# Sorted context rows as fp16 pairs, turned by the load instead of by TensorE

## The chip, the cores and the metric

The kernel runs on one core of one Trainium2 chip. The metric is the device time of one execution in microseconds; lower is better. A core has TensorE (PE, matrix products, with PEld its weight loads), VectorE (DVE), ScalarE (ACT), GpSimd (POOL) and SyncE (SP, which here only issues DMAs), each with its own instruction stream; they meet at semaphores. SP's DMAs go through one hardware queue (q1 in the profile), POOL's indirect ones through a software queue (q0). Sixteen DMA engines serve both.

## The reference, cut to what matters

A block with three residual parts on x (32 batches of 32 tokens, 512 wide): causal cross attention to a context, a second attention of its own form, and the part that matters here, a feed-forward layer of 8 heads with 8 experts per head, of which each token picks two for its values and two for its output:

```
q, k    = x @ q_w[h], x @ k_w[h]                   # 128 wide
v       = sum over e of gate_v[h, e] * (x @ v_w[h, e])
ctx     = softmax(q k^T / sqrt(128)) v              # one row of 128 per token and head
weighted = ctx[..., None, :] * gate_o[..., None]    # gate_o is zero but for the two picked experts
out     = sum over h, e of weighted @ o_w[h, e]     # 128 -> 512
x       = x + out
```

## The kernel before

All 1,024 tokens lie in 8 tiles of 128. Every large product is made of three fp16 products (high by high, high by low, low by high), since each operand is split into a rounded fp16 part and the fp16 rest. One product of a 128x128 stationary tile with 512 columns is one matmul instruction.

**The heads.** A first stretch (to 286.6 us in the profile) holds everything up to head 0's context; its order is written out in a table. Then come steps 1 to 7, of which 2 to 6 are a loop. Step h does, on PE, the queries and keys of head h (48 matmuls), the values of head h for all experts (16 groups of 12 matmuls, called n = 0 to 15 here, each into one of four PSUM banks), with the scores after n = 1 and half of the context after n = 13, and then the output products of head h-1: 23 tiles of three matmuls. The second half of head h's context comes after output tile 2. Head 7's output is computed densely at the end (192 matmuls).

**The sorting.** For heads 0 to 6 a context row is written twice to a scratch array in DRAM (`rows_dram`, 24 x 128 rows of 128 words), at the places where the rows of its two experts are collected, so that each tile of 128 sorted rows belongs to one expert. ACT copies the context from PSUM to `ctx_rows` in two halves (`take_context`, L950), POOL scatters it with 16 indirect DMAs of 128 rows (`scatter`, L730), SP loads all 23 tiles back (`load_sorted`, L500, a row of 128 words to a partition). The output product needs them turned, with the 128 values over the partitions. So PE turns them, four at a time, behind n = 7 to 12 (`turn_sorted`, L1869: 5 groups of 4 transposes and one of 3, fp32), ACT evicts the high part (`sorted_high`, L956) and DVE the low part (`sorted_low`, L1360) into `rows_hl`, from which `output_tile` reads.

The output tiles are evicted by ACT (L964, three of four) and DVE (L1353, the fourth), stored two at a time by SP (`put_rows`, L514) to a second scratch array, and in the next step gathered back to the tokens by POOL (`gather`, L743, 16 indirect DMAs) and added by DVE (`add_rows`, L1368 and L1370).

**The queues.** Each engine does its work in the order of its stream. POOL's order in step h: gathers of head h-2 for four tiles, `normalise(h)` (L751), the other four, then the scatter of head h in two halves. SP's order in step h: `load_sorted(h-1)`, then the next `v_w` load (L523, which waits until DVE has split the output weights, L1343), the 12 stores of head h-1's output, the next `o_w` load (L536). The sorted load waits for all 16 scatters of its head and for the buffer:

```
                sp.wait_ge(rows_scattered, h * 256 + 256)
                if not is_head(h, 0):
                    sp.wait_ge(rows_turned, h * SG)
```

ACT's order in step h: output weights high (L931), the exponentials, next query and key weights, the six `sorted_high` with the first half of the next value weights (L915) after the third, `take_context(h, 0)`, then the output evictions with `take_context(h, 1)` after tile 2. DVE's order follows PE's: four `take_qk`, 16 `take_values` (L1398, L1400) with small work between them, among it the six `sorted_low`, then its output evictions with the weights' low parts between them.

Of the kernel before, what the change touches and what calls it, by code (L numbers as in the profile page):

```python
# [26 lines left out]
OT = ST - 1  # L27
SG = ST // 4
PUTS = 4
# [157 lines left out]
def ctx_at(h, f):  # L187
    return h * 2 + f


def perceiver_kernel(nc, x, ctx_t, wk, wv, wq, wo, wqkv_t, wout_t, sel_v_t, sel_o_t,
                     qk_t, v_w, o_w, bq, bk, bv, bo, bout, temp, route_scale, out, rows_dram, outs_dram, gate_dram):
    ctx = ExitStack()
    with ctx:
# [61 lines left out]
        def words(region, off, size):  # L256
# [55 lines left out]
               for k in range(PUTS)]  # L312
        ctx_rows = words(r_w, 24 * KB, N).rearrange("p (t d) -> p t d", t=NT)
        ctxT = words(r_w, 24 * KB, N)
# [4 lines left out]
                 for z in range(2)]  # L319
        rows_sorted = words(r_mid, 0, ST * P).rearrange("p (j d) -> p j d", j=ST)  # L320
        rows_hl = [half_view(r_mid, 12 + 6 * z, (ST * P,), "p (n) -> p n") for z in range(2)]
        back = r_qk[:, :].rearrange("p (t s n) -> p t s n", t=NT, s=2)
# [15 lines left out]

        def sortedb(g):
            return psum[ACC + 1 - g % 2]  # L340

# [17 lines left out]
        sel_ready, expert_ready, tiles_ready = sem("sel_ready"), sem("expert_ready"), sem("tiles_ready")  # L359
        rows_turned, rows_hi, rows_lo = sem("rows_turned"), sem("rows_hi"), sem("rows_lo")  # L360
        out_taken = sem("out_taken")
# [13 lines left out]
        turned_zero, turned_ready = sem("turned_zero"), sem("turned_ready")  # L375
        ctx_ready, ctx_free = sem("ctx_ready"), sem("ctx_free")

# [50 lines left out]
        def _(sp):  # L428
# [66 lines left out]
            def load_sorted(h):  # L495

                sp.wait_ge(rows_scattered, h * 256 + 256)
                if not is_head(h, 0):
                    sp.wait_ge(rows_turned, h * SG)
                sp.dma_start(rows_sorted[:, 0:OT, :], rows_dram[0:OT * P, :].rearrange("(j p) d -> p j d", p=P))\  # L500
                    .then_inc(rows_loaded, 16)

# [49 lines left out]
        def _(pool):  # L552
# [165 lines left out]
            def scatter(h, f):  # L718

                if f == 0:  # L720
                    pool.wait_ge(pos_now_ready, h + 1)
                    if is_head(h, 0):
                        pool.wait_ge(rows_cleared, 16 * (ST // NT))
                    else:
                        pool.wait_ge(rows_loaded, h * 16)
                pool.wait_ge(ctx_free, ctx_at(h, f) + 1)
                for t in range(f * TH, (f + 1) * TH):
                    for s in range(2):
                        n = t * 2 + s
                        pool.indirect_dma_start(rows_dram, bass.IndirectOffsetOnAxis(ap=pos_now[:, n:n + 1], axis=0),  # L730
                                                ctx_rows[:, t, :], None).then_inc(rows_scattered, 16)

# [50 lines left out]
        def _(act):  # L783
# [160 lines left out]
            def take_context(h, f):  # L944

                act.wait_ge(ctx_ready, ctx_at(h, f) + 1)
                if is_head(h, FH - 1):
                    act.copy(ctxT[:, f * HALF:(f + 1) * HALF], ctxb(f)[:, :]).then_inc(ctx_free, 1)
                else:
                    act.copy(ctx_rows[:, f * TH:(f + 1) * TH, :].rearrange("p t d -> p (t d)"), ctxb(f)[:, :])\  # L950
                        .then_inc(ctx_free, 1)

            def sorted_high(h, g):
                act.wait_ge(rows_turned, h * SG + (g + 1))
                w = min(D, OT * P - g * D)
                act.activation(rows_hl[0][:, g * D:g * D + w], sortedb(g)[:, 0:w], ACT.Copy, scale=ASCALE)\  # L956
                    .then_inc(rows_hi, 1)

# [14 lines left out]
            def step(h, last=False):  # L973
# [5 lines left out]
                if last:  # L979
                    act.wait_ge(gates_out, 1)  # L980
                    act.copy(gates_turned, sortedb(0)[0:NT * E, 0:P]).then_inc(gates_in, 1)
                else:
                    next_weights(h, 0)
                for g in range(SG):
                    sorted_high(h - 1, g)
                    if g == 2 and not last:
                        next_weights(h, 1)
                    if g == 0 and last:
                        act.wait_ge(acc_ready, acc_at("xv", h, NT - 1) + 1)
                        out_weights_high(h, o_hl_last, 0)  # L990
                take_context(h, 0)
# [40 lines left out]
        def _(dve):  # L1032
# [322 lines left out]

            def sorted_low(h, g):
                dve.wait_ge(rows_hi, h * SG + (g + 1))
                w = min(D, OT * P - g * D)
                cols = slice(g * D, g * D + w)
                dve.scalar_tensor_tensor(out=rows_hl[1][:, cols], in0=sortedb(g)[:, 0:w], scalar=ASCALE,  # L1360
                                         in1=rows_hl[0][:, cols], op0=ALU.mult, op1=ALU.subtract)\
                    .then_inc(rows_lo, 1)

# [85 lines left out]
            def step(h, first=False, last=False):  # L1449

                dve.wait_ge(acc_free, free_at("xv", h - 1, 2 * NT - 1) + 1)
                g = gates[:, :, h * E:(h + 1) * E] if isinstance(h, int) else gates[:, :, bass.ds(h * E, E)]
# [5 lines left out]
                for m in range(4):  # L1458
                    take_qk(h, m)
                    if first and m == 0:  # L1460
                        tile_experts()
                    if first and m == 1:
                        output_gates()
                for n in range(2 * NT):
                    if n % TH == 0 and n < NT:
                        dve.wait_ge(ctx_ready, ctx_at(h - 1, n // TH) + 1)
                    take_values(h, n)
                    if n in (1, 3):
                        out_weights_low(h - 1, o_hl, n // 2)
                    if n == 2:  # L1470
                        head_scores(h)
                    if n == 4:
                        softmax_sums(h)
                    if n == 6:
                        turn_head(h)
                    if n == 7 and not last:
                        place_rows(h)
                    if 8 <= n < 8 + SG:
                        sorted_low(h - 1, n - 8)
                    if not first and n in (8, 11, 14, 15):  # L1480
                        add_rows(h - 2, (8, 11, 14, 15).index(n))
                    if last and n == 9:
                        out_weights_low(h, o_hl_last, 0)
                for i in range(SG):
                    if 4 * i + 3 < OT:
                        take_out(h - 1, 4 * i + 3)
                    if last:
                        if i < 2:
# [20 lines left out]
            def gate_context(t):  # L1509

                dve.wait_ge(ld_gates[t % 4], 16 * (t // 4) + 16)
                if t % TH == 0:
                    dve.wait_ge(ctx_free, ctx_at(FH - 1, t // TH) + 1)
                if t >= 2:
# [56 lines left out]
        def _(pe):  # L1571
# [208 lines left out]
            def turn_gates():  # L1780

                pe.wait_ge(last_gates, 1)
                pe.wait_ge(rows_lo, (FH - 2) * SG - 1)
                pe.transpose(sortedb(0)[0:NT * E, 0:P], gate_last.rearrange("p t e -> p (t e)"), ident[:, :])\
                    .then_inc(gates_out, 1)
# [39 lines left out]
            def head_scores(h):  # L1825
# [4 lines left out]
                else:  # L1830
                    pe.wait_ge(acc_free, free_at("qk", h, 3) + 1)
                    pe.wait_ge(score_free, h)
                    if not is_head(h, 1):
                        pe.wait_ge(rows_lo, h * SG - SG)
                for t in range(NT):
# [19 lines left out]

            def turn_sorted(h, g):

                if g == 0:
                    pe.wait_ge(rows_loaded, h * 16 + 16)
                    if is_head(h, FH - 2):  # L1860
                        pe.wait_ge(gates_in, 1)
                    elif not is_head(h, 0):
                        pe.wait_ge(rows_lo, h * SG - 1)
                elif g == 1:
                    pe.wait_ge(score_free, h + 2)
                else:
                    pe.wait_ge(rows_lo, h * SG + (g - 1))
                for i in range(min(4, OT - 4 * g)):
                    last = pe.transpose(sortedb(g)[:, tile(i)], rows_sorted[:, 4 * g + i, :], ident[:, :])  # L1869
                last.then_inc(rows_turned, 1)  # L1870

            offsets = [pe.alloc_register(f"expert{j}") for j in range(OT)]
# [8 lines left out]
            def output_tile(h, j, off):  # L1881

                begin_head("out", h, j)
                if j % 4 == 0:
                    pe.wait_ge(rows_lo, h * SG + (j // 4 + 1))
                bank = accb(acc_bank("out", j))
# [21 lines left out]
            def step(h):  # L1908
# [3 lines left out]
                for n in range(2 * NT):  # L1912
# [77 lines left out]
```

## Time and profile before

| | |
|---|---|
| median of 3 runs | 843.43 us (841.83 to 845.18) |
| the profiled execution: own time, span | 845.69 us, 843.9 us |
| mean granted clock of TensorE | 0.974 of full speed |
| busy in the span | PE 94%, DVE 72%, POOL 43%, ACT 33% |
| DMA | 147.46 MB, 175 GB/s over the span |

A group line of the profile names the line of the kernel, the engine and the operation, what is written and read, how often, the busy time with the mean duration of one, and the idle time of that engine just before with what ended it. An instruction's duration overlaps that of its neighbour on PE, so the cost of PE work is read from start to start. The steps of the heads run from 286.6 to 798.8 us; a step in the loop takes 72.3 us.

### The profile page before, as it was taken

The page shows a single profiled execution, that of the slowest core. Times are in us where ns is not written, and L with a number is a line of the kernel's source. Part 1 is how long each engine was busy: PE and PEld are TensorE (multiplying, and loading weights), DVE is VectorE, ACT ScalarE, POOL GpSimd, SP SyncE. Part 2 cuts the span into 40 slices and gives each one's busy share as a digit, 9 for nine tenths or more (in the row PEclk, how much of TensorE's full clock was granted, in tenths as well). Part 3 has the DMA queues.
Part 4 walks back from the last instruction along what each step waited for, and adds up shares of the span by engine and source line. Part 5 has one row for each costly group of instructions (what it writes and reads, how often), then busy time and mean ns, then how long its engine had stood idle before and what let it go on. Part 6 is the DMA issues. An engine that isn't in the chain of part 4 may idle for free.

```text
span 843.9 us, 17123 instructions
## 1 busy us (share of the span) xinstructions
PE 796.2 (94%) x6549; PEld 396.8 (47%) x6550; DVE 610.5 (72%) x1194; ACT 281.9 (33%) x384; POOL 362.8 (43%) x395
## 2 busy tenths in 40 slices
PE   6899959868998999999999999999999999999998
PEld 2455544433554444444544544554454455445443
DVE  5733864587896876548777886877778687688886
ACT  5633723532402122431342252233225214231710
POOL 3722472342006360653264376337428535751044
PEclk9999979969999999999999999999999999999999
DMA  9330124000000333597198459719827963984766
GB/s 338 137 151 4 42 62 153 1 2 0 2 2 0 110 103 135 196 352 271 42 343 307 153 212 362 256 56 358 319 96 262 357 211 111 360 282 156 271 194 220
DMA packets 56217, 147.46 MB, mean 175 GB/s; under 512 B 7680, under 2 KB 10816, under 8 KB 54112
## 3 DMA queue, kind: packets, MB, share of 16 engines
q1 hardware_dynamic: 43040, 108.91, 35.9%
q0 software_dynamic: 12544, 36.71, 13.3%
q10 hardware_dynamic: 576, 1.05, 0.3%
q8 instruction: 39, 0.64, 0.3%
q14 instruction: 18, 0.15, 0.1%
HBM read 93.40 MB, written 53.25 MB: 174 GB/s over the span
## 4 chain that ended last, share of the span: by engine, by line
PE 66%; DVE 12%; POOL 7%; DMA 6%; issue 5%; ACT 3%; SPq 1%; POOLq 0%; DVEq 0%; ACTq 0%
PE bank L1576 49%; PE bank L1888 9%; DMA outs_dram<-r_mid 2%; POOL rows_dram L730 2%; POOL r_qk L743 2%; PE bank L1869 2%; PE bank L1853 2%; DVE r_w L1400 1%; DMA bias_cols<-bk 1%; DMA r_mid<-rows_dram 1%; PE bank L1682 1%; DVE xt_split L1095 1%; DMA r_qk<-outs_dram,r_pt 1%; PE bank L1838 1%; ACT r_split L915 1%
## 5 line engine op out<-in xcount | busy, mean ns | idle before, releaser
L1576 PE MATMUL bank<-r_split,xt_split 128*128 128x512 f16 x1536 | 343.0, 379 | 0.0
L1576 PEld LDWEIGHTS bank<-r_split,xt_split 128*128 128x128 f16 x1536 | 149.6, 98 | 167.6
L730 POOL DMA_INDIRECT rows_dram<-r_w,r_pt x112 | 142.2, 1270 | 138.7 <-ACT r_w L950 105.1
L1400 DVE SCALAR_TENSOR_TENSOR r_w<-bank,gate_h,r_w 128x128 f32<-128x128 f32 x448 | 156.7, 350 | 51.6 <-PE bank L1576 38.0
L743 POOL DMA_INDIRECT r_qk<-outs_dram,r_pt x112 | 113.4, 1013 | 94.5 <-DVE r_pt L1444 47.5
L1888 PE MATMUL bank<-r_w,r_mid 128*128 x483 | 107.0, 379 | 2.1 <-ACT r_w L964 2.0
L1576 PE MATMUL bank<-xt_split,r_v 128*128 128x512 f16 x384 | 84.6, 379 | 1.6 <-DVE r_w L1400 0.8
L1888 PEld LDWEIGHTS bank<-r_w,r_mid 128*128 128x128 f16 x483 | 47.2, 98 | 58.1 <-issue 6.3
L956 ACT ACTIVATE r_mid<-bank 128x512 f16<-128x512 f32 (+1 forms) x42 | 24.3, 579 | 139.6 <-PE bank L1869 139.6
L1576 PEld LDWEIGHTS bank<-xt_split,r_v 128*128 128x128 f16 x384 | 37.0, 98 | 47.9 <-ACT r_mid L964 3.2
L1576 PE MATMUL bank<-r_w,xt_split 128*128 128x512 f16 (+1 forms) x288 | 53.6, 344 | 3.1 <-issue 3.1
L931 ACT ACTIVATE r_w<-r_stage 128x2048 f16<-128x2048 f32 x14 | 26.0, 1902 | 82.5 <-DMA r_stage<-o_w 82.5
L964 ACT COPY r_w<-bank 128x512 f32<-128x512 f32 x63 | 34.8, 590 | 48.9 <-PE bank L1888 37.0
L1576 PE MATMUL bank<-xt_split,r_w 128*128 128x512 f16 x192 | 47.3, 400 | 4.0 <-DVE xt_split L1095 3.6
L1381 DVE TENSOR_SCALAR r_v<-bank 128x512 f32<-128x512 f32 x32 | 21.9, 689 | 28.3 <-PE bank L1576 28.1
L1398 DVE TENSOR_SCALAR r_w<-bank,gate_h 128x128 f32<-128x128 f32 x64 | 22.1, 345 | 28.0 <-PE bank L1576 27.6
L1904 PE MATMUL bank<-r_split,xt_split 128*128 128x512 f16 x192 | 41.6, 379 | 0.3 <-issue 0.3
L964 ACT COPY r_mid<-bank 128x512 f32<-128x512 f32 x63 | 36.1, 589 | 16.4 <-PE bank L1888 8.2
L1576 PEld LDWEIGHTS bank<-r_w,xt_split 128*128 128x128 f16 x288 | 24.9, 102 | 29.0 <-issue 10.9
L751 POOL TENSOR_TENSOR r_s<-r_s,ssum 128x256 f32<-128x256 f32 x8 | 4.9, 613 | 68.9 <-DVE ssum L1420 68.9
L915 ACT ACTIVATE r_split<-r_stage 128x2048 f16<-128x2048 f32 x16 | 30.5, 1907 | 11.7 <-PE bank L1576 11.7
L1337 DVE SCALAR_TENSOR_TENSOR r_split<-r_stage,r_split 128x2048 f16<-128x2048 f32 x14 | 32.0, 2283 | 0.7 <-ACT r_split L915 0.7
(211 smaller groups left out, 940.4 us busy)
## 6 DMA issues: line engine op xcount, KB each, us to landing
outs_dram<-r_w SPq DMA_DIRECT2D x42, 512.0 KB, 4.2
outs_dram<-r_mid SPq DMA_DIRECT2D x35, 512.0 KB, 4.4
r_stage<-v_w SPq DMA_DIRECT2D x8, 2048.0 KB, 7.6
r_stage<-o_w SPq DMA_DIRECT2D x8, 2048.0 KB, 11.8
r_v<-qk_t SPq DMA_DIRECT2D x8, 512.0 KB
r_v<-gate_dram SPq DMA_DIRECT2D x8, 512.0 KB, 6.7
xres<-x SPq DMA_DIRECT2D x2, 1024.0 KB, 12.2
out<-xres SPq DMA_DIRECT2D x8, 256.0 KB, 3.9
```

The lines of the kernel that those rows point to most:

```text
L730: pool.indirect_dma_start(rows_dram, bass.IndirectOffsetOnAxis(ap=pos_now[:, n:n + 1], axis=0), ctx_rows[:, t, :], None).then_inc(rows_sca ...
L743: pool.indirect_dma_start(back[:, t, s, :], None, outs_dram, bass.IndirectOffsetOnAxis(ap=pos_back[:, n:n + 1], axis=0))\
L915: act.activation(v_hl[0][:, c], stage_v[:, c].rearrange("p (k n) -> p k n", k=KD), ACT.Copy, scale=WSCALE).then_inc(vw_hi, 1)
L931: act.activation(hl[0][:, c * EC:(c + 1) * EC], stage_v[:, c].rearrange("p (e n) -> p e n", e=EC), ACT.Copy, scale=WSCALE).then_inc(ow_hi, 1)
L956: act.activation(rows_hl[0][:, g * D:g * D + w], sortedb(g)[:, 0:w], ACT.Copy, scale=ASCALE)\
L964: act.copy(put[j // 2 % PUTS][:, j % 2 * D:(j % 2 + 1) * D], accb(acc_bank("out", j))[:, :])\
L1337: dve.scalar_tensor_tensor(out=v_hl[1][:, c].rearrange("p k n -> p (k n)"), in0=stage_v[:, c], scalar=WSCALE, in1=v_hl[0][:, c].rearrange( ...
L1398: ins = dve.tensor_scalar(v, part, scale, None, ALU.mult)
L1400: ins = dve.scalar_tensor_tensor(out=v, in0=part, scalar=scale, in1=v, op0=ALU.mult, op1=ALU.add)
L1576: last = pe.matmul(bank[:, 0:width], stat(a, k), mov(b, k), start=(k == 0 and (a, b) == (0, 0)), stop=(k == KD - 1 and a == 1))
L1888: last = pe.matmul(bank[:, :], rows_hl[a][:, tile(j)], o_rows[b][:, bass.ds(off[j], D)], start=((a, b) == (0, 0)), stop=(a == 1))
L1904: last = pe.matmul(bank[:, :], gated[a][t % 4][:, e, :], o_hl_last[b][:, e, :], start=(e == 0 and (a, b) == (0, 0)), stop=(e == E - 1 and ...
```

## The change

The context is split when it leaves PSUM. `ctx_rows` becomes `ctx_pairs`, the same bytes seen as a row of 128 fp16 high parts followed by 128 fp16 low parts: ACT writes the high parts (scaled by 16), and DVE, in a new `context_low`, the low parts. A scattered row is still 512 bytes. SP loads the rows with one `dma_start_transpose` per head, which takes the scratch array as 2,944 x 256 fp16 and writes it turned, straight to where `rows_hl` lies. `turn_sorted`, `sorted_high`, `sorted_low`, their semaphores and the buffer `rows_sorted` are gone. `rows_hl` is now the load's destination, so the load waits for the last output tile of the head before, and only output tile 0 waits for the load.

```diff
+        rows_split = [half_view(r_w, 24, (NT, 2, P), "p (t z d) -> p t z d", t=NT, z=2)[:, :, z] for z in range(2)]
-        rows_sorted = words(r_mid, 0, ST * P).rearrange("p (j d) -> p j d", j=ST)
-        rows_hl = [half_view(r_mid, 12 + 6 * z, (ST * P,), "p (n) -> p n") for z in range(2)]
+        rows_both = half_view(r_mid, 12, (2, OT * P), "p (z n) -> p z n", z=2)
+        rows_hl = [rows_both[:, z, :] for z in range(2)]
...
                 sp.wait_ge(rows_scattered, h * 256 + 256)
                 if not is_head(h, 0):
-                    sp.wait_ge(rows_turned, h * SG)
-                sp.dma_start(rows_sorted[:, 0:OT, :], rows_dram[0:OT * P, :].rearrange("(j p) d -> p j d", p=P))\
-                    .then_inc(rows_loaded, 16)
+                    sp.wait_ge(acc_ready, acc_at("out", h - 1, ST - 1) + 1)
+                sp.dma_start_transpose(rows_both, rows_dram.bitcast(F16)[0:OT * P, :]).then_inc(rows_loaded, 16)
...
             def take_context(h, f):
+                if f == 0 and not is_head(h, 0):
+                    act.wait_ge(rows_scattered, h * 256)
                 act.wait_ge(ctx_ready, ctx_at(h, f) + 1)
...
-                    act.copy(ctx_rows[:, f * TH:(f + 1) * TH, :].rearrange("p t d -> p (t d)"), ctxb(f)[:, :])\
-                        .then_inc(ctx_free, 1)
+                    act.activation(rows_split[0][:, f * TH:(f + 1) * TH], ctxb(f).rearrange("p (t d) -> p t d", t=TH),
+                                   ACT.Copy, scale=ASCALE).then_inc(ctx_hi, 1)
...
-                for g in range(SG):
-                    sorted_high(h - 1, g)
-                    if g == 2 and not last:
-                        next_weights(h, 1)
-                    if g == 0 and last:
-                        act.wait_ge(acc_ready, acc_at("xv", h, NT - 1) + 1)
-                        out_weights_high(h, o_hl_last, 0)
+                if last:
+                    act.wait_ge(acc_ready, acc_at("xv", h, NT - 1) + 1)
+                    out_weights_high(h, o_hl_last, 0)
+                else:
+                    next_weights(h, 1)
                 take_context(h, 0)
...
-            def sorted_low(h, g):
...
+            def context_low(h, f):
+                dve.wait_ge(ctx_hi, ctx_at(h, f) + 1)
+                mine = slice(f * TH, (f + 1) * TH)
+                dve.scalar_tensor_tensor(out=rows_split[1][:, mine], in0=ctxb(f).rearrange("p (t d) -> p t d", t=TH),
+                                         scalar=ASCALE, in1=rows_split[0][:, mine], op0=ALU.mult, op1=ALU.subtract)\
+                    .then_inc(ctx_free, 1)
...
+                if first:
+                    context_low(0, 0)
                 dve.wait_ge(acc_free, free_at("xv", h - 1, 2 * NT - 1) + 1)
...
                     if first and m == 0:
+                        context_low(0, 1)
                         tile_experts()
...
-                    if 8 <= n < 8 + SG:
-                        sorted_low(h - 1, n - 8)
+                    if n == 2 * NT - 1 and not last:
+                        context_low(h, 0)
                     if not first and n in (8, 11, 14, 15):
                         add_rows(h - 2, (8, 11, 14, 15).index(n))
...
+                    if i == 0 and not last:
+                        context_low(h, 1)
...
-                if j % 4 == 0:
-                    pe.wait_ge(rows_lo, h * SG + (j // 4 + 1))
+                if j == 0:
+                    pe.wait_ge(rows_loaded, h * 16 + 16)
...
-                    if NT - 1 <= n < NT - 1 + SG:
-                        turn_sorted(h - 1, n - (NT - 1))
```

## Rows read from the trace of the kernel before

**Rows 1.** The page: busy time, and the chain that ended last, by line.
```profile
PE 796.2 (94%) x6549; PEld 396.8 (47%) x6550; DVE 610.5 (72%) x1194; ACT 281.9 (33%) x384; POOL 362.8 (43%) x395
...
PE bank L1576 49%; PE bank L1888 9%; DMA outs_dram<-r_mid 2%; POOL rows_dram L730 2%; POOL r_qk L743 2%; PE bank L1869 2%; PE bank L1853 2%; DVE r_w L1400 1%; DMA bias_cols<-bk 1%; DMA r_mid<-rows_dram 1%; PE bank L1682 1%; DVE xt_split L1095 1%; DMA r_qk<-outs_dram,r_pt 1%; PE bank L1838 1%; ACT r_split L915 1%
```

**Rows 2.** Windows by step: step 1 and step 3.
```profile
286.60:361.90 75.30, 72.35 (x414) 35.30 (x411) 51.06 (x107) 22.93 (x32) 36.29 (x33) 1.00 0.48 167
...
434.80:507.00 72.20, 72.20 (x412) 35.26 (x412) 56.00 (x113) 23.36 (x33) 35.94 (x33) 1.00 0.68 240
```

**Rows 3.** Timeline of PE in step 3: start, us, instructions merged.
```profile
466.73 0.60 PE L1869 MATMUL bank<-ident,r_mid 128*128 128x128 f32 x4
467.17 2.75 PE L1576 MATMUL bank<-r_split,xt_split 128*128 128x512 f16 x12
469.76 0.60 PE L1869 MATMUL bank<-ident,r_mid 128*128 128x128 f32 x4
...
490.86 2.10 PE L1888 MATMUL bank<-r_w,r_mid 128*128 x9
...
507.02 10.53 PE L1576 MATMUL bank<-xt_split,r_v 128*128 128x512 f16 x48
```

**Rows 4.** Waits of PE from 286 to 800 us: total, times, longest.
```profile
PE bank L1888 <- ACT r_w L964: 2.0, 2, 1.3
PE bank L1869 <- DMA r_mid<-rows_dram: 1.3, 1, 1.3
PE bank L1869 <- DVE r_mid L1360: 0.8, 1, 0.8
```

**Rows 5.** Line L500, the sorted load: time from issue to landing.
```profile
DMA to landing us min/median/max: 7.9/11.7/19.4
```

**Rows 6.** The page's DMA issues: the next value weights.
```profile
r_stage<-v_w SPq DMA_DIRECT2D x8, 2048.0 KB, 7.6
```

**Rows 7.** Timeline of SP's queue in step 3.
```profile
446.58 0.69 SPq L500 DMA_DIRECT2D r_mid<-rows_dram  x1
460.31 0.33 SPq L523 DMA_DIRECT2D r_stage<-v_w  x1
```

**Rows 8.** Timeline of POOL, steps 3 and 4.
```profile
438.27 1.15 POOL L730 DMA_INDIRECT rows_dram<-r_w,r_pt  x1 [0.30 <-issue]
442.70 0.97 POOL L743 DMA_INDIRECT r_qk<-outs_dram,r_pt  x1 [3.29 <-DMA outs_dram<-r_mid]
...
462.35 0.61 POOL L751 TENSOR_TENSOR r_s<-r_s,ssum 128x256 f32<-128x256 f32 x1 [9.90 <-DVE ssum L1420]
...
487.27 1.00 POOL L730 DMA_INDIRECT rows_dram<-r_w,r_pt  x1 [14.40 <-ACT r_w L950]
...
512.03 0.96 POOL L730 DMA_INDIRECT rows_dram<-r_w,r_pt  x1 [0.30 <-issue]
```

**Rows 9.** Timeline of DVE in step 3: the last value group.
```profile
491.34 1.50 DVE L1400 SCALAR_TENSOR_TENSOR r_w<-bank,gate_h,r_w 128x128 f32<-128x128 f32 x4
```

**Rows 10.** Groups by line: the low part of the sorted rows.
```profile
L1360 DVE SCALAR_TENSOR_TENSOR r_mid<-bank,r_mid 128x512 f16<-128x512 f32 (+1 forms) x42 | 27.6, 658 | 0.0
```

**Rows 11.** Timeline of PE in step 1: the first transposes and the first output tiles.
```profile
319.96 0.66 PE L1869 MATMUL bank<-ident,r_mid 128*128 128x128 f32 x4 [1.31 <-DMA r_mid<-rows_dram]
...
344.13 2.11 PE L1888 MATMUL bank<-r_w,r_mid 128*128 x9
```

**Rows 12.** Timeline of SP's queue in step 1.
```profile
312.01 0.80 SPq L500 DMA_DIRECT2D r_mid<-rows_dram  x1
```

**Rows 13.** Timeline of POOL and of DVE at the start of step 1.
```profile
287.24 2.04 POOL L730 DMA_INDIRECT rows_dram<-r_w,r_pt  x1 [7.34 <-ACT r_w L950]
...
288.11 0.19 DVE L1453 TENSOR_SCALAR gate_h<-r_att 128x64 f32<-128x64 f32 x1
```

**Rows 14.** Windows in step 3: busy time of the engines, then clock, DMA share, GB/s.
```profile
442.00:458.00 16.00, 16.00 (x136) 7.47 (x135) 9.77 (x21) 5.07 (x4) 7.62 (x8) 1.00 1.01 361
...
474.00:488.00 14.00, 14.00 (x76) 7.65 (x74) 10.64 (x26) 4.09 (x6) 0.73 (x1) 1.00 0.05 17
```

More of the change, by code:

```diff
@@ L27 @@
 OT = ST - 1
-SG = ST // 4
 PUTS = 4
@@ L312, in perceiver_kernel @@
                for k in range(PUTS)]
-        ctx_rows = words(r_w, 24 * KB, N).rearrange("p (t d) -> p t d", t=NT)
+        ctx_pairs = words(r_w, 24 * KB, N).rearrange("p (t d) -> p t d", t=NT)
+        rows_split = [half_view(r_w, 24, (NT, 2, P), "p (t z d) -> p t z d", t=NT, z=2)[:, :, z] for z in range(2)]
         ctxT = words(r_w, 24 * KB, N)
@@ L337, in scoreb, with gateb @@
             return psum[ACC]
-        def sortedb(g):
-            return psum[ACC + 1 - g % 2]
+        def gateb():
+            return psum[ACC + 1]
         def ctxb(f):
@@ L359, in perceiver_kernel @@
         sel_ready, expert_ready, tiles_ready = sem("sel_ready"), sem("expert_ready"), sem("tiles_ready")
-        rows_turned, rows_hi, rows_lo = sem("rows_turned"), sem("rows_hi"), sem("rows_lo")
         out_taken = sem("out_taken")
@@ L375, in perceiver_kernel @@
         turned_zero, turned_ready = sem("turned_zero"), sem("turned_ready")
-        ctx_ready, ctx_free = sem("ctx_ready"), sem("ctx_free")
+        ctx_ready, ctx_hi, ctx_free = sem("ctx_ready"), sem("ctx_hi"), sem("ctx_free")
         w_hi = {n: sem(f"hi_{n}") for n in WEIGHTS}
@@ L730, in scatter @@
                         pool.indirect_dma_start(rows_dram, bass.IndirectOffsetOnAxis(ap=pos_now[:, n:n + 1], axis=0),
-                                                ctx_rows[:, t, :], None).then_inc(rows_scattered, 16)
+                                                ctx_pairs[:, t, :], None).then_inc(rows_scattered, 16)
             def gather(h, t):
@@ L944, in take_context @@
             def take_context(h, f):
+                if f == 0 and not is_head(h, 0):
+                    act.wait_ge(rows_scattered, h * 256)
                 act.wait_ge(ctx_ready, ctx_at(h, f) + 1)
                 if is_head(h, FH - 1):
-                    act.copy(ctxT[:, f * HALF:(f + 1) * HALF], ctxb(f)[:, :]).then_inc(ctx_free, 1)
+                    act.copy(ctxT[:, f * HALF:(f + 1) * HALF], ctxb(f)[:, :]).then_inc(ctx_hi, 1)
                 else:
-                    act.copy(ctx_rows[:, f * TH:(f + 1) * TH, :].rearrange("p t d -> p (t d)"), ctxb(f)[:, :])\
-                        .then_inc(ctx_free, 1)
[L953 to L957, printed above, removed]
+                    act.activation(rows_split[0][:, f * TH:(f + 1) * TH], ctxb(f).rearrange("p (t d) -> p t d", t=TH),
+                                   ACT.Copy, scale=ASCALE).then_inc(ctx_hi, 1)
             def take_out(h, j):
@@ L980, in step @@
                     act.wait_ge(gates_out, 1)
-                    act.copy(gates_turned, sortedb(0)[0:NT * E, 0:P]).then_inc(gates_in, 1)
+                    act.copy(gates_turned, gateb()[0:NT * E, 0:P]).then_inc(gates_in, 1)
                 else:
                     next_weights(h, 0)
-                for g in range(SG):
-                    sorted_high(h - 1, g)
-                    if g == 2 and not last:
-                        next_weights(h, 1)
-                    if g == 0 and last:
-                        act.wait_ge(acc_ready, acc_at("xv", h, NT - 1) + 1)
-                        out_weights_high(h, o_hl_last, 0)
+                if last:
[3 more added lines that the diff above has]
+                    next_weights(h, 1)
                 take_context(h, 0)
@@ L1354, in take_out @@
                     .then_inc(acc_free, 1)
-            def sorted_low(h, g):
[L1357 to L1362, printed above, removed]
+            def context_low(h, f):
[4 more added lines that the diff above has]
+                    .then_inc(ctx_free, 1)
             def add_rows(h, t):
@@ L1483, in step @@
                         out_weights_low(h, o_hl_last, 0)
-                for i in range(SG):
+                for i in range(ST // 4):
                     if 4 * i + 3 < OT:
                         take_out(h - 1, 4 * i + 3)
+                    if i == 0 and not last:
+                        context_low(h, 1)
                     if last:
@@ L1512, in gate_context @@
                 if t % TH == 0:
-                    dve.wait_ge(ctx_free, ctx_at(FH - 1, t // TH) + 1)
+                    dve.wait_ge(ctx_hi, ctx_at(FH - 1, t // TH) + 1)
                 if t >= 2:
@@ L1782, in turn_gates @@
                 pe.wait_ge(last_gates, 1)
-                pe.wait_ge(rows_lo, (FH - 2) * SG - 1)
-                pe.transpose(sortedb(0)[0:NT * E, 0:P], gate_last.rearrange("p t e -> p (t e)"), ident[:, :])\
+                pe.transpose(gateb()[0:NT * E, 0:P], gate_last.rearrange("p t e -> p (t e)"), ident[:, :])\
                     .then_inc(gates_out, 1)
@@ L1832, in head_scores @@
                     pe.wait_ge(score_free, h)
-                    if not is_head(h, 1):
-                        pe.wait_ge(rows_lo, h * SG - SG)
                 for t in range(NT):
@@ L1854, in head_context @@
                 last.then_inc(ctx_ready, 1)
[L1856 to L1870, printed above, removed]
             offsets = [pe.alloc_register(f"expert{j}") for j in range(OT)]
```

## The prediction

> **What bounds it.** I read the page first [rows 1]. PE is busy for 94% of the span, and the chain that ended last is mostly PE's products at L1576 and L1888. DVE, at 72%, is next. The windows by step say it more sharply [rows 2]: in step 3 PE is busy for 72.20 of 72.20 us, DVE for 56.0, ACT for 23.4, POOL for 35.9. So in the steps of the heads each microsecond taken from PE's stream comes off the time, as long as no wait takes its place. PE's waits over all seven steps are few [rows 4]: 2.0 us for evictions of output tiles by ACT, 1.3 us for the first sorted load, 0.8 us once for DVE's low part in step 7. The clock is at its full level (1.00, that is 2.4 GHz) in these windows before, and nothing there changes it while PE stays busy.
>
> **What PE sheds.** Read from start to start [rows 3]: four transposes begin at 466.73 and the matmuls behind them at 467.17, so they cost 0.44 us, 0.109 us each, though the rows show 0.60 us of overlapping durations. The 12 matmuls of the next group take 2.59 us to the following transposes, with no gap. A head has 23 transposes: 23 x 0.109 = 2.5 us. Seven heads: 17.5 us. With the transposes go two of PE's waits, 1.3 us in step 1 and 0.8 us in step 7 [rows 4, 11]. Sum: 19.6 us. The removed work of ACT and DVE (six evictions per head on each; DVE's cost 27.6 us in all [rows 10]) gives nothing of its own, since both engines wait for PE in between.
>
> **What is added.** DVE gets 14 `context_low` (two per head, seven heads) of about 0.66 us, by the row of the same operation at the same 512 columns [rows 10]: 9.2 us against 27.6 us taken away. They lie beside PE's matmuls; DVE's 16 us of idle time per step [rows 2] cover them, and if they did not, 1.3 us per head would be late, 9 us in all. ACT's split costs what its copy cost.
>
> What moves is the scatter. Before, POOL could start once ACT had copied the first half, at 487.27 [rows 8]. Now it waits for `context_low(h, 0)`, which stands behind the last value group of DVE: that group ends at 491.34 + 1.50 = 492.8 [rows 9], plus 0.66, plus the 0.5 to 1 us that such a notice takes. That is some 7 us later against PE's stream. Measure from the start of a step (434.80 here). The 16 scatters took from 487.27 to 513.0, 25.7 us; they used to end 5 or 6 us into the next step, and now end at 12 to 13. Queued behind them on POOL are the gathers, then `normalise`, which DVE needs for head h's probabilities. The first gather waited for the last store and started 7.9 us in; now it starts at 13, four tiles of gathers take 10 us, and POOL is at `normalise` at 23. That one ran at 27.5 us in, for it waits 9.9 us for DVE [rows 8]. So 4 us of slack are left and this delay stops there; beyond it, each microsecond would be a microsecond per head.
>
> The load was issued 11.8 us into the step, 7 us after the last scatter's issue [rows 7, 8]; now at 19 to 20 us. Its new wait, for the last output tile of the head before, is over when the step begins. Its deadline has moved the other way: from the transposes after n = 7 to the first output tile, at 490.86, less the 2.5 us that PE saves: 53.6 us in. So the load has 34 us. In step 1 the lag is smaller: DVE is free for `context_low(0, 0)` at 288.1 and POOL starts at about 289.7 instead of 287.24 [rows 13]; the issue moves from 312.0 to 314.4 [rows 12], the deadline is 344.13 - 1.3 - 2.5 = 340.3 [rows 11], and the window is 26 us.
>
> **The load's own time, T.** No row shows a transposing load. The plain one took 7.9 to 19.4 us from issue to landing, median 11.7 [rows 5], for the same 1.5 MB in pieces of 512 bytes; the 7.9 is the one in step 1, where the rows it brings were waited for at 319.96 [rows 11, 12]. Low end: T = 11.7. The turned load has twice as many pieces, of 256 bytes; at the same time for each, T = 15.8 in step 1 and 23.4 in the others. High end: the nearest path in this trace that works tile by tile is POOL's, 16 scatters of 128 rows in 25.7 us, 1.6 us each [rows 8]. The load is 23 tiles of 128 rows, or 46 of 128 x 128: T = 37 to 74. I take T = 16 to 23, since SP's queue is the one that moved these same bytes. Then it lands before the deadline in each step. The DMA engines have room: after the saturated stretch (share 1.01 from 442 to 458) they are all but idle from 474 to 488 [rows 14]. Behind the load on SP's queue is `v_w`, issued at 25.5 us in, landing in 7.6 [rows 6, 7]; if it had to wait for the whole load it would land near 50, and ACT, which now stands at L915 ahead of `take_context`, would still be in time for the output tiles if T is under some 29 us.
>
> The Trainium skill bears on T twice, and its pages differ. In "VectorE: DVE Perf Modes", section "The three transpose paths", a 128x128 tile by the DMA path is put at 1309 ns against 390 ns for TensorE; 46 tiles in a row would be an estimated 60 us, over the deadline. In "Advanced Engine Details and Errata", section "X-Bar Transpose (TRN2)", transposing DMAs are as fast as regular ones; by that the sum stays at its 19.6 us. For TensorE the trace has 0.109 us a tile back to back, far under 390 ns, so I read the first figures as those of one tile alone.
>
> **The sum.** The profiled execution took 845.69 us with a span of 843.9, 2.3 us over the median. The saving is a difference within the span, so it is taken off the median: 843.43 - 19.6 = 823.8. The small stalls for output evictions (2.0 us, [rows 4]) may vanish or double, as the scatters now lie later against the stores; and up to 3 us may be lost in places. I forecast 824, its own range 820 to 829.
>
> **Rivals.**
> (a) The load turns tile by tile (slower). T = 37 to 74 us, middle 56: the first output tile waits 56 - 34 = 22 us in six steps and 30 us in step 1, 162 us; with 19.6 saved, 986. At the low end, T = 37, 3 x 6 + 11 = 29 us are lost, and the time is 853. For it: nothing in the trace bears out a fast turn. Against it: one instruction of SP covers all tiles, and plain loads of this queue land in 8 to 19 us. It decides from T = 36, where the loss (2 x 6 + 10) passes 20 us. Chance 0.13. (By the 1309 ns of the Trainium skill, "VectorE: DVE Perf Modes", "The three transpose paths", T would be an estimated 60 us and the time 1,014.)
> (b) The load is hidden in the loop, but its traffic or its lateness costs something: T of 26 to 35, or `v_w` held up behind it, or stores of output tiles that wait longer. Doubling the stalls of rows 4 is 3 us; T = 30 costs 4 us in step 1, and up to 1 us per later step through `v_w`, 6 us more. Together 829 to 838, say 833. Chance 0.12.
> (c) The gain is real but DVE or POOL is the next bound: `normalise` late by more than its 4 us of slack, because POOL's indirect DMAs stretch under load. 3 us late in each of the five loop steps is 15 us: 839, at the edge of what this kernel's measurement can tell from no change (0.5%, 4 us). Chance 0.04.
> The forecast has 0.71.
>
> **How the numbers follow.** Faster by over 0.5%: the forecast, (b) and part of (c), 0.84. Within 0.5%: 0.03. Slower: (a), 0.13. The range 819 to 839 leaves out (a) and the edges of the others.
>
> **What would show it.** Right: no L1869, L956 or L1360; PE busy for all of a step of about 69.8 us in the loop; the load landing less than 34 us after its issue, with no wait of L1888 for it; the first scatter about 57 us into a step, the first gather at 13, and POOL still waiting for DVE at L751. Wrong: PE's first L1888 of a step waiting for the load (a); a wait of ACT at L915 for `v_w`, or longer ones at L964 (b); DVE's transposes at L1432 waiting for POOL (c). What would break the forecast outright is a turning rate below 1.5 MB in 34 us.

## The result, and the profile after

Over 13 executions of each kernel the changed one took 839.4 us (829.3 to 848.1) and the one before 846.1 us; the ratio is 0.9885 (95% interval 0.9853 to 0.9917). The change makes the kernel faster by 1.2%, some 10 us. The ratios, here and below, leave out executions more than 1.5% above the fastest of their kernel (here 842.4, 846.1 and 848.1 us), which the medians count; by the medians the gain is 0.8%, 6.7 us. The forecast was 2.3%, 19.6 us. About half of the gain is missing.

The page of the kernel after, its busy times and the chain by line, against [rows 1]:

```profile
PE 785.2 (94%) x6388; PEld 380.1 (45%) x6389; DVE 594.4 (71%) x1166; ACT 258.5 (31%) x342; POOL 369.5 (44%) x395
...
PE bank L1572 52%; PE bank L1865 8%; DMA outs_dram<-r_mid 3%; DMA r_stage<-o_w 3%; POOL r_qk L741 2%; PE bank L1846 2%; PE bank L1614 2%; DVE r_w L1391 1%; ACT r_mid L958 1%; PE bank L1678 1%; DVE xt_split L1087 1%; PE bank L1831 1%; PE bank L1660 1%; PE bank L1644 1%; POOL rstd L635 1%
```

The transposes are gone from the chain and their 161 instructions from PE's count. New in the chain is a DMA, `r_stage<-o_w`, with 3% of the span, which is where to look. The profiled execution took 839.65 us, span 837.9, so 6.0 us less than the profiled one before. The windows by step say where (the columns as in [rows 2]: PE, PEld, DVE, ACT, POOL busy, granted clock, DMA share, GB/s):

```profile
289.90:359.90 70.00, 69.74 (x392) 32.70 (x391) 50.25 (x105) 19.63 (x26) 30.01 (x26) 1.00 0.50 168
...
501.40:571.50 70.10, 69.91 (x390) 32.72 (x391) 53.87 (x109) 19.98 (x27) 37.51 (x34) 1.00 0.92 250
...
712.20:793.00 80.80, 73.40 (x390) 33.96 (x390) 53.39 (x105) 21.77 (x30) 26.16 (x26) 0.94 0.86 237
```

| stretch | before | after | difference | forecast |
|---|---|---|---|---|
| ahead of step 1 | 286.6 | 289.9 | +3.3 | 0 |
| steps 1 to 6 | 437.6 | 422.3 | -15.3 | -16.3 |
| step 7 | 74.6 | 80.8 | +6.2 | -3.3 |
| from head 7's output to the end | 45.1 | 44.9 | -0.2 | 0 |

Steps 1 to 6 do what was forecast, to 1 us. The missing time is in step 7: 9.5 us. (The 3.3 us ahead of step 1 vary from one execution to the next: a second profile of the same changed kernel, below, has 286.6 us there, the same as before.) PE in step 7:

```profile
736.46 23.47 PE L1572 MATMUL bank<-r_split,xt_split 128*128 128x512 f16 x108
766.33 2.07 PE L1846 MATMUL bank<-r_p,r_w 128*128 128x128 f32 x8 [6.41 <-DVE r_w L1391]
769.13 7.63 PE L1572 MATMUL bank<-r_split,xt_split 128*128 128x512 f16 x24 [0.72 <-issue]
```

PE waits 6.4 us for DVE's value groups in front of the context product. Behind it 24 matmuls take 7.63 us where they take 5.34 elsewhere, and the 8 products of the context took 2.07 instead of 1.05. The granted clock had fallen to 0.50 of full speed (1.2 GHz) while PE sat idle, and it came back to full speed only by 774 us. Read in slices of 2 us it was 0.88 from 762 to 764, 0.50 from 764 to 772 and 0.56 from 772 to 774:

```profile
764.00:772.00 8.00, 4.95 (x15) 2.82 (x16) 6.14 (x17) 0.59 (x1) 0.00 (x0) 0.50 0.39 156
```

So the wait costs over three microseconds more than its own length. ACT and DVE in the same stretch show what DVE was waiting for:

```profile
749.93 1.50 DVE L1391 SCALAR_TENSOR_TENSOR r_w<-bank,gate_h,r_w 128x128 f32<-128x128 f32 x4
759.21 1.91 ACT L929 ACTIVATE r_split<-r_stage 128x2048 f16<-128x2048 f32 x1 [22.29 <-DMA r_stage<-o_w]
759.82 1.76 SPq L491 DMA_DIRECT2D r_v<-gate_dram  x4
761.15 2.29 DVE L1335 SCALAR_TENSOR_TENSOR r_split<-r_stage,r_split 128x2048 f16<-128x2048 f32 x1 [9.72 <-ACT r_split L929]
```

In step 7, and only there, DVE splits half of the next output weights (`out_weights_low(h, o_hl_last, 0)`) behind value group 9. It stood 9.7 us for them, with value groups 10 to 15 behind it in its stream. ACT had waited 22.3 us for the DMA. SP's queue in step 7, and the time to landing of the turning load (L499) and of this o_w load (L523):

```profile
726.72 10.83 SPq L499 DMA_TRANSPOSE r_mid<-rows_dram  x1
737.69 1.14 SPq L523 DMA_DIRECT2D r_stage<-o_w  x1
```

```profile
DMA to landing us min/median/max: 7.7/17.7/29.1
```

```profile
DMA to landing us min/median/max: 21.4/21.4/21.4
```

The o_w load took 21.4 us from issue, behind a turning load in flight. Before, beside gathers, the same load had taken 7.6 us (L525 there) and landed in time:

```profile
DMA to landing us min/median/max: 7.6/7.6/7.6
```

The turning load holds SP for 5.6 to 16.7 us, where the plain one took 0.7 [rows 7], and it lands in 17 to 29 us in steps 2 to 7, but in 7.7 us in step 1, where no gathers run. In step 4, while it was in flight, the DMA engines show a share of 1.16 and move 119 GB/s; before, at a share of 1.01, they moved 361 [rows 14]:

```profile
517.00:536.00 19.00, 18.99 (x149) 8.99 (x149) 16.97 (x39) 3.06 (x3) 12.29 (x12) 1.00 1.16 119
```

### The profile page after: what moved, and what is told of

Its sections match the earlier page's. It is cut to its first block, busy times and chain, and to the rows that moved or that the text cites. A ratio compares the mean times of both kernels' runs of the same rounds, so it can differ in the third digit from the quotient of the medians.

```text
span 837.9 us, 16608 instructions
## 1 busy us (share of the span) xinstructions
PE 785.2 (94%) x6388; PEld 380.1 (45%) x6389; DVE 594.4 (71%) x1166; ACT 258.5 (31%) x342; POOL 369.5 (44%) x395
## 3 DMA queue, kind: packets, MB, share of 16 engines
q10 hardware_dynamic: 576, 1.05, 0.4%
## 4 chain that ended last, share of the span: by engine, by line
PE 68%; DVE 12%; DMA 7%; issue 5%; POOL 5%; ACT 3%; POOLq 0%; ACTq 0%; DVEq 0%; SPq 0%
PE bank L1572 52%; PE bank L1865 8%; DMA outs_dram<-r_mid 3%; DMA r_stage<-o_w 3%; POOL r_qk L741 2%; PE bank L1846 2%; PE bank L1614 2%; DVE r_w L1391 1%; ACT r_mid L958 1%; PE bank L1678 1%; DVE xt_split L1087 1%; PE bank L1831 1%; PE bank L1660 1%; PE bank L1644 1%; POOL rstd L635 1%
## 5 line engine op out<-in xcount | busy, mean ns | idle before, releaser
L1572 PE MATMUL bank<-r_split,xt_split 128*128 128x512 f16 x1536 | 338.4, 381 | 0.7 <-issue 0.7
L728 POOL DMA_INDIRECT rows_dram<-r_w,r_pt x112 | 139.7, 1247 | 163.8 <-DVE r_w L1351 130.7
L741 POOL DMA_INDIRECT r_qk<-outs_dram,r_pt x112 | 122.9, 1097 | 87.5 <-DVE r_pt L1435 54.6
L1572 PE MATMUL bank<-r_w,xt_split 128*128 128x512 f16 (+1 forms) x288 | 55.7, 353 | 3.3 <-issue 3.1
L1881 PE MATMUL bank<-r_split,xt_split 128*128 128x512 f16 x192 | 41.6, 379 | 0.3 <-issue 0.3
L1335 DVE SCALAR_TENSOR_TENSOR r_w<-r_stage,r_w 128x2048 f16<-128x2048 f32 x14 | 32.0, 2282 | 0.0
L1572 PEld LDWEIGHTS bank<-xt_split,r_w 128*128 128x128 f16 x192 | 18.8, 101 | 27.5 <-issue 8.6
```

The source lines that it names most:

```text
L741: pool.indirect_dma_start(back[:, t, s, :], None, outs_dram, bass.IndirectOffsetOnAxis(ap=pos_back[:, n:n + 1], axis=0))\
L1335: dve.scalar_tensor_tensor(out=hl[1][:, c * EC:(c + 1) * EC].rearrange("p e n -> p (e n)"), in0=stage_v[:, c], scalar=WSCALE, in1=hl[0][:, ...
L1572: last = pe.matmul(bank[:, 0:width], stat(a, k), mov(b, k), start=(k == 0 and (a, b) == (0, 0)), stop=(k == KD - 1 and a == 1))
L1881: last = pe.matmul(bank[:, :], gated[a][t % 4][:, e, :], o_hl_last[b][:, e, :], start=(e == 0 and (a, b) == (0, 0)), stop=(e == E - 1 and ...
```

## The experiments

Each edit is against the changed kernel. Ratios are to the kernel before on the same chip, with the 95% interval. The theory (A): the loss is step 7's o_w load, late because of the turning load, and DVE's place for it. The first rivals: crowded transfers cost time everywhere (B), or one execution's clock (C).

**1. In step 7 only, o_w ahead of the turning load.**

```diff
-                load_sorted(h - 1)
+                if not last:
+                    load_sorted(h - 1)
                 sp.wait_ge(ow_lo, h * 2)
...
                     sp.dma_start(r_stage[:, :], o_w[h]).then_inc(ld_exp, 16)
+                    load_sorted(h - 1)
```

> In step 7 alone, SP issues the o_w load ahead of the turning load. Theory A (the 9.5 us lost in step 7 come from o_w, held up behind the turning load on SP's queue, for which DVE waits in front of a value group): step 7 falls from 80.8 to about 71.5 us, PE's 6.4 us wait at the context product is gone, and the time is 0.977 of the kernel before. Rival B (the turning load's traffic costs time wherever it overlaps other transfers, and step 7 was only where the profile happened to show it): step 7 gains less than 4 us or gives it back in a wait of the first output tile for the load, and the time stays at 0.985 or above. Rival C (the missing time is the clock's and lies before the heads): ratio unchanged at 0.988.

Measured: 0.9778 (0.9738 to 0.9818). Step 7 took 72.9 us, PE's wait at the context was gone, and o_w, issued 0.4 us ahead of the turning load, landed in 8.4 us. The turning load held SP for 24.6 us; SP's queue then ran late into the stores of the output tiles, and PE waited there:

```profile
776.27 5.47 PE L1867 MATMUL bank<-r_w,r_mid 128*128 x24 [1.73 <-ACT r_w L960]
782.41 2.11 PE L1867 MATMUL bank<-r_w,r_mid 128*128 x9 [0.67 <-ACT r_w L960]
```

An edit to step 7 alone brings back 9 us of the 10. B and C are out as the main cause.

**2. In all steps, the weights ahead of the turning load** (the same reordering without the condition).

> In all seven steps, SP issues the load of v_w (o_w in step 7) ahead of the turning load. Theory A: as with step 7 alone, 0.977, since in steps 1 to 6 the late v_w costs ACT nothing but idle time. ACT's wait at L913 for v_w falls from 20 us to about 2 us a step. Rival B: more than step 7 alone, 0.970 to 0.974, because slower executions lose time in the loop too, and the spread of the runs narrows. Against both: the turning load starts 26 us into a step instead of 15, with 27 us to its deadline; if it takes over 27 us there, the first output tile waits.

Measured: 0.9782 (0.9742 to 0.9821), the same as with step 7 alone, so the late `v_w` of steps 1 to 6 cost nothing, as the prediction had it. The turning load, now beside v_w and the second half of the gathers, took 26.1 us in the median and held SP for 24; its last one made the first output tile wait, by 0.5 us. Its times to landing:

```profile
DMA to landing us min/median/max: 7.4/26.1/28.1
```

Step 7 took 74.9 us here, 2 us more than in experiment 1, with PE waiting 2.9 us at once for the eviction of an output tile by ACT. ACT's wait for `v_w` fell from 20 us a step to 11, not to the 2 expected.

**3. DVE takes o_w's low part after value group 13.**

```diff
-                    if last and n == 9:
+                    if last and n == 13:
                         out_weights_low(h, o_hl_last, 0)
```

> The transfers stay as they are; DVE does the low part of o_w for step 7 after value group 13 instead of 9. Theory A: the late o_w (47 us into the step in the profile) then holds up nothing that PE needs, step 7 is 71 to 73 us and the ratio 0.977 to 0.979. Rival B: the transfers collide as before, ratio 0.985 or above. Rival C: 0.988.

Measured: 0.9816 (0.9759 to 0.9873), between what A and B expected; the executions lay between 824.5 and 837.7 us. In the profiled one the turning load of step 7 took 33.8 us, o_w landed 54 us into the step, and DVE waited 7.1 us for it after group 13 as well; PE then waited for DVE, 5.2 us within the output tiles and 1.3 us at the second half of the context. Four value groups are not enough room in an execution as late as this. The expectation of 71 to 73 us for the step was wrong for it (80.3).

**4. A plain load in place of the turning one** (the same bytes to the same place; the rows stay unturned, so the turn is left out of what is computed).

```diff
+        rows_plain = words(r_mid, 12 * KB, OT * P).rearrange("p (j d) -> p j d", j=OT)
...
-                sp.dma_start_transpose(rows_both, rows_dram.bitcast(F16)[0:OT * P, :]).then_inc(rows_loaded, 16)
+                sp.dma_start(rows_plain, rows_dram[0:OT * P, :].rearrange("(j p) d -> p j d", p=P)).then_inc(rows_loaded, 16)
```

> The turning load is replaced by a plain load of the same 1.5 MB to the same place, so the rows reach the output products unturned; the turn is left out of the computation. It prices the turning itself. Theory A: the plain load lands in some 12 us and SP is free after 1 us, step 7 is 71.5 us, ratio 0.977, no better than the two reorderings. Rival B: clearly better than these, 0.970 to 0.973, the difference being what the turning costs in traffic. Rival C: 0.988.

Measured: 0.9765 (0.9728 to 0.9801); step 7 took 70.3 us, the load landed in 10.7 us (8.0 to 11.5). This is the forecast's sum without its disturbance: 2.35% of the time, 19.6 us having been 2.3%. Turning by DMA costs nothing beside it that these runs can tell, once it is placed well (experiment 6).

**5. o_w of step 7 issued by ACT, on another hardware queue.**

```diff
                 if not last:
                     sp.dma_start(r_stage[:, :], v_w[h + 1]).then_inc(ld_exp, 16)
-                else:
-                    sp.dma_start(r_stage[:, :], o_w[h]).then_inc(ld_exp, 16)
...
                 if last:
+                    act.wait_ge(ow_lo, h * 2)
+                    act.dma_start(r_stage[:, :], o_w[h]).then_inc(ld_exp, 16)
                     act.wait_ge(acc_ready, acc_at("xv", h, NT - 1) + 1)
```

> In step 7 the o_w load is issued by ACT on its own hardware queue, 25 us into the step, while SP's turning load is in flight; nothing else moves. Theory A1 (the two share one queue, and o_w waits behind the turning load's packets there): o_w lands in 8 to 12 us instead of 21, step 7 is 71.5 to 73 us, ratio 0.977. Theory A2 (the turning load holds the DMA engines themselves, so that whatever is issued beside it crawls): o_w still takes about 20 us, step 7 stays near 80 us, ratio 0.986 to 0.989.

Measured: 0.9879 (0.9823 to 0.9935). On a queue of its own o_w took 25.2 us. The step took 84.8 us, and PE waited longer than in any other run:

```profile
DMA to landing us min/median/max: 25.2/25.2/25.2
...
PE bank L1846 <- DVE r_w L1391: 11.0, 2, 10.2
```

So o_w is late without SP being held and without the order of one queue. That order still shows: in the four profiles where o_w stands behind the turning load on SP's queue, it lands 6.0 to 6.9 us after it, whereas here it landed 4.3 us ahead of it, and the turning load took 40.5 us. The 32 KB store of the gate table, still on SP's queue, landed 0.7 us after the turning load. What is issued while the turning load and the gathers are in flight is slow on either queue; what went out just ahead of it, in experiments 1 and 2, was not (8.4 and 8.7 us).

**6. The turning load after the gathers.** SP issues the weights first, waits for all 16 gathers of the step, then issues the turning load.

```diff
-                load_sorted(h - 1)
                 sp.wait_ge(ow_lo, h * 2)
...
+                if h > 1:
+                    for t in range(NT):
+                        sp.wait_ge(rows_back[t], (h - 1) * 32)
+                load_sorted(h - 1)
```

> In steps 2 to 7, SP issues v_w (o_w in step 7), then waits until the 16 gathers of the step have landed (about 43 us in), and only then issues the turning load. Theory G (the turning load is slow because it runs beside the gathers; alone, as in step 1, it takes 7.7 us): it lands in 8 to 9 us in all steps, at 51 to 52 us in, before the first output tile at 53.6, and the ratio is 0.976 to 0.978. Theory S (it is slow for another reason in the loop, 17 to 29 us of its own): it lands at 60 to 70 us in, PE's first output tile waits 6 to 16 us in each of six steps, and the ratio is 1.03 to 1.10.

Measured: 0.9748 (0.9722 to 0.9774), the executions within 823.7 to 826.9 us. The turning load lands in 7.7 to 8.7 us in every step. It is issued 41 us into a step and lands by 50, before the first output tile. Even alone it fills the DMA engines for that time: SP's queue has 94% of them from 749.5 to 757.5 us (the third line: packets, MB, share of the 16 engines), with 6,000 packets, nearly all under 512 bytes:

```profile
L499 SPq DMA_TRANSPOSE r_mid<-rows_dram x7: 5655/5812/6049, 319.0 to 749.5; - x7
...
DMA to landing us min/median/max: 7.7/7.9/8.7
...
q1 hardware_dynamic: 6000, 1.54, 93.8%
```

```profile
498.10:568.10 70.00, 69.87 (x389) 32.64 (x389) 53.70 (x109) 19.98 (x27) 37.44 (x34) 1.00 0.76 250
708.30:778.50 70.20, 69.96 (x390) 32.75 (x391) 53.55 (x105) 21.70 (x30) 27.34 (x26) 1.00 0.84 275
```

Step 7 is like the others. This version beats both kernels: the one before by 2.5%, and the changed one, which ran unedited on the same chip (experiment 7), by 1.0% (0.9748 against 0.9848), or 1.4% against its 0.9885 over 13 executions.

**7. The changed kernel again.**

> The changed kernel again, unedited, for a second profile. Theory A: step 7 is again 8 to 10 us longer than the 71.3 us expected, with a wait of PE for DVE's value groups, while steps 2 to 6 take 70.0 to 70.6 us each. Theory C (a matter of one execution's clock): step 7 comes out at 71 to 73 us and the difference sits in the stretch ahead of the heads.

Measured: 0.9848 (0.9781 to 0.9914). In the profiled execution (830.98 us) step 7 took 76.0 us, less than expected but 4.7 us over the 71.3 that were forecast, with PE's wait of 2.4 us in the same place; steps 2 to 6 took 69.8 to 70.7. Here o_w landed 43.0 us into the step, in the first profile 46.9, in the fifth experiment 50.7, and the step took 76.0, 80.8 and 84.8 us: a microsecond later is a little over a microsecond longer. That would account for the spread of the changed kernel's executions, 829.3 to 848.1 us; the versions without the collision spread over 5 us or less (experiments 4, 6 and 8). It is not shown for the executions that were not profiled. C is out.

**8. v_w beside the turning load, but no gathers.** The order of experiment 2, and POOL waits:

```diff
                 normalise(h)
+                pool.wait_ge(rows_loaded, h * 16)
                 for t in range(TH, NT):
                     gather(h - 2, t)
```

> SP's order as in the second experiment (v_w ahead of the turning load, both about 25 us into a step), and POOL holds the second half of its gathers back until the turning load has landed, so that the load has v_w beside it but no gathers. Theory G (gathers are what stretches it): it lands in 10 to 15 us instead of 26, the gathers in 4 to 5 us, ratio 0.975 to 0.977. Rival V (any other transfer beside it does, v_w as well): it still takes over 20 us, the gathers start at 50 us in or later, run into the stores of the output tiles, and the ratio is 0.985 or above.

Measured: 0.9756 (0.9727 to 0.9785). With 2 MB of v_w beside it the turning load landed in 12.7 us, against 26.1 with v_w and gathers:

```profile
L499 SPq DMA_TRANSPOSE r_mid<-rows_dram x7: 5852/10647/11530, 319.3 to 735.0; - x7
...
DMA to landing us min/median/max: 8.0/12.7/14.1
```

It is the indirect gathers that collide with it. They are slowed about as much as they slow: their median time to landing was 4.6 us before, 10.3 in the changed kernel, 3.7 here and 4.0 in experiment 6. The lines are the gathers before, the gathers in the changed kernel, and SP's queue in the changed kernel from 517 to 534 us:

```profile
DMA to landing us min/median/max: 3.5/4.6/9.7
...
DMA to landing us min/median/max: 3.6/10.3/19.1
...
q1 hardware_dynamic: 4856, 1.24, 84.0%
```

By these shares and counts, 16 engines times the share times the window over the packets, a packet of the turning load took an estimated 47 ns beside the gathers and 20 ns alone (experiment 6). What it is in the gathers that does this (the indirect addressing, the software queue or the size of their packets) no run separates.

**9. The transfers left as they are, both users of o_w moved to the output tiles.**

```diff
-                if last:
-                    act.wait_ge(acc_ready, acc_at("xv", h, NT - 1) + 1)
-                    out_weights_high(h, o_hl_last, 0)
-                else:
+                if not last:
                     next_weights(h, 1)
...
+                    if last and j == 5:
+                        out_weights_high(h, o_hl_last, 0)
...
-                    if last and n == 9:
-                        out_weights_low(h, o_hl_last, 0)
...
+                        if i == 1:
+                            out_weights_low(h, o_hl_last, 0)
```

> All transfers as in the changed kernel. In step 7, ACT and DVE split the first half of o_w during the output tiles (57 us in or later) and not before; so a late o_w holds up neither ACT's context eviction nor DVE's value groups. Theory A: step 7 takes 70.3 to 73 us in the profile and the ratio is 0.976 to 0.979, though the turning load, the gathers and o_w land as late as before. Rival B (the crowded transfers cost time by themselves in other places too): 0.983 or above.

Measured: 0.9864 (0.9817 to 0.9911). As A expected, nothing waited for o_w any more, but the time did not come back: the step took 78.9 us in the profile. SP's queue in step 7 and PE's waits tell why:

```profile
724.67 20.94 SPq L499 DMA_TRANSPOSE r_mid<-rows_dram  x1
745.66 0.57 SPq L523 DMA_DIRECT2D r_stage<-o_w  x1
746.28 0.60 SPq L485 DMA_DIRECT2D gate_dram<-r_pt  x1
767.45 1.76 SPq L491 DMA_DIRECT2D r_v<-gate_dram  x4
769.56 1.25 SPq L512 DMA_DIRECT2D outs_dram<-r_w  x2
```

```profile
PE bank L1864 <- ACT r_w L958: 4.1, 1, 4.1
...
DVE r_mid L1512 <- DMA r_v<-gate_dram: 3.7, 1, 3.7
```

Behind o_w, SP stores the gate table and waits for it before it reads it back. That 32 KB store took 21.2 us to land, 0.8 us after the o_w load ahead of it on the queue; SP was at the first output store only at 769.6, 6 us after the first output tile, and ACT waited 3.9 us for a store to free a buffer. So theory A was right about the source and named only the first victim: the late turning load delays all of what SP does in step 7, and when DVE no longer waits, the output stores do. B, that it costs time everywhere, doesn't follow either: steps 3 to 6 took 69.8 to 70.7 us here too.

## Why the prediction fell short

**What PE sheds: right in sum.** Step 4 went from 72.4 to 70.1 us, forecast 69.8. Over the five steps of the loop 9.9 us came of 12.5, and in step 1 5.4 us came where 3.8 were forecast. 1.3 us of both differences is one wait of PE for an output eviction, which stood in step 1 before and stands in step 2 now; the other 1.3 us that the loop lacks are not traced to a cause. Experiment 4 puts the whole gain at 2.35% where 2.3% was forecast.

**What DVE gets: right.** `context_low` took 0.68 us (forecast 0.66) with no wait behind it.

**What moves: right.** In step 4 the first scatter was 57.2 us in (forecast 57), the first gather at 12.5 (13), and POOL still waited 3.7 us for DVE at `normalise` (4). The load went out 15.6 us in, earlier than the 19 to 20 said; its lag behind the last scatter was 4.4 us, not 7.

**The load's own time: the size right by luck, its nature missed.** T was put at 16 to 23 and was 17.7 in the median, 29.1 at most; no first output tile waited, as forecast. But I took T as what twice the pieces cost, 15.8 us in step 1. By itself the turning load takes 7.7 us, no more than the plain one (7.9); the rest of the 17 to 29 us comes with the transfers beside it, the gathers above all. Its 7.7 us agree with the Trainium skill, "Advanced Engine Details and Errata", section "X-Bar Transpose (TRN2)", that such a load is as fast as a regular one, for a load left alone. Beside the gathers it does not hold here: 17.0 to 29.1 us in steps 2 to 7, where the plain load of experiment 4 took 11.5 at most. The other figure of the Trainium skill, 1309 ns a tile in "VectorE: DVE Perf Modes", section "The three transpose paths", would have made 46 tiles an estimated 60 us; nothing here bears out adding it up.

**The step that failed: "The DMA engines have room", and what is behind the load on SP's queue.** I asked whether T met its own deadline and whether `v_w` could be late in the loop (it could: experiment 2). I did not go through step 7, whose stream differs at three places: the load behind is o_w, DVE wants it behind value group 9, and SP's queue holds the gate table, too. Its deadline there is some 37 us in, not 50, and it came at 43.0 and 46.9 in the two profiles of the changed kernel. PE's wait for it, with the lower clock behind the wait, is the 9.5 us that step 7 lacks. And I read room from the idle stretch at 474 to 488 [rows 14], but the load is issued before that, in the stretch that was already at a share of 1.01, and it takes up nearly all 16 engines even alone (94% in experiment 6). Rival (b) had the mechanism, `v_w` held up and stores that wait, priced at 829 to 838; not the place or the size, 9.5 us in one step. The measured 839.4 lies outside the forecast's own 820 to 829 and just above the 839 that took in the rivals.

## What to carry to other kernels

When a transfer is made slower or moved, walk through what stands behind it on its queue in each step of the kernel, the first and last ones by themselves, since their streams differ from the loop's: here six steps out of seven had slack and the seventh gave back half of the gain. The turning DMA did best where no indirect transfer was in flight; when the load ran, not what it moves, was worth 1.0 to 1.4% of the time. And moving a victim of a late transfer uncovers the next; moving the transfer cures them all.

## What the runs showed of the hardware

- A turning load of 1.5 MB alone: 7.7 to 8.7 us to landing, as fast as a plain one (7.9 to 8.0 in step 1). Beside 2 MB of plain load: 12.7 us. Beside indirect gathers, and in part plain loads: 17.0 to 40.5 us, and the DMA engines then show a share of 1.16 at 119 GB/s.
- What was issued while it and the gathers were in flight was slow as well, on its own queue or on another: 2 MB of o_w took 17.5 to 25.2 us instead of 7.6 to 8.7, gathers 10.3 us instead of 4.6 in the median, a store of 32 KB behind them 17.8 to 28.9 us instead of 2.1 (experiment 6). A 2 MB load issued just ahead of it was not slowed: 8.4 and 8.7 us.
- On one queue the later transfer landed last: o_w 6.0 to 6.9 us after the turning load, the 32 KB store 0.7 to 0.8 us after what stood ahead of it.
- Its issue is long: SP was held for 5.7 to 6.0 us when it ran alone (experiment 6) and up to 26.1 us when crowded, where a plain load of the same bytes held it for 0.7.
- During a wait of 6.4 us in step 7, TensorE's granted clock fell to 0.50; it was there from 764 to 772 us and at full speed by 774, and 24 matmuls took 7.63 us instead of 5.34.
